# Three loops unrolled: experts, feed-forward and router with another order of work on each engine

**Trace summary.** One profiled execution on the slowest core, in us unless ns is written; L12 is line 12 of the kernel. 1 busy time (PEld: TensorE's weight loads), 2 busy tenths in 40 slices (PEclk: granted clock), 3 DMA queues, 4 the chain that ended last, 5 costly groups with the idle time before them and its releaser, 6 DMA issues. The chain is left out here.

```text
span 3682.6 us, 52617 instructions
## 1 busy us (share of the span) xinstructions
PE 2585.1 (70%) x18246; PEld 1759.9 (48%) x18246; DVE 1986.5 (54%) x4350; ACT 1080.3 (29%) x1867; POOL 1113.3 (30%) x1833
## 2 busy tenths in 40 slices
PE   5588888888885679999966499604766577504766
PEld 2344444444443446666544377304655255204655
DVE  5577777777775356666333556392111476392111
ACT  4111111111112335555423256201111266201111
POOL 1334334333332311111012400103443554103443
PEclk9899999999996879999988689655555599755555
DMA  2434333333321000000000000102332100103332
GB/s 82 95 82 82 82 82 82 82 82 82 81 57 36 9 1 2 2 2 2 2 6 12 6 3 4 47 0 66 66 67 43 36 4 4 47 0 66 66 68 41
DMA packets 228844, 154.68 MB, mean 42 GB/s; under 512 B 119164, under 2 KB 218772, under 8 KB 224532
## 3 DMA queue, kind: packets, MB, share of 16 engines
q1 hardware_dynamic: 203286, 135.06, 16.3%
q0 software_dynamic: 16896, 12.60, 2.5%
q10 hardware_dynamic: 8448, 4.20, 0.4%
HBM read 127.57 MB, written 23.21 MB: 41 GB/s over the span
## 5 line engine op out<-in xcount | busy, mean ns | idle before, releaser
L2266 POOL TENSOR_TENSOR cell1s_keep<-cell1s_S,cell1s_gate 128x256 f32<-128x256 f32 x512 | 315.3, 616 | 617.7 <-DVE cell1s_decay L2291 617.7
L2359 PE MATMUL cell1s_psP<-cell_dm,cell_lhs 104*128 104x256 f32 x1024 | 358.2, 431 | 200.5 <-DVE cell_dm L2299 193.6
L2338 ACT ACTIVATE cell1s_psU<-cell1s_psP 128x256 f32<-128x256 f32 x512 | 188.4, 368 | 838.4 <-PE cell1s_psP L2359 838.4
L2359 PEld LDWEIGHTS cell1s_psP<-cell_dm,cell_lhs 104*128 104x128 f32 x1024 | 152.9, 188 | 405.5 <-DVE cell_dm L2299 371.8
L2305 DVE TENSOR_TENSOR cell1s_wt<-cell1s_psU,cell1s_gate 128x256 f32<-128x256 f32 x512 | 217.4, 425 | 215.2 <-ACT cell1s_psU L2338 215.2
L2347 PE MATMUL cell1s_psR<-cell1s_S,cell1s_lhs 128*72 128x256 f32 x1028 | 308.4, 381 | 15.7 <-POOL cell1s_lhs L2259 14.4
L2354 PE MATMUL cell1s_psP<-cell1s_decay,ident 128*128 128x256 f32 x1024 | 305.4, 380 | 8.3 <-DVE cell1s_decay L2291 8.3
L782 DVE TENSOR_REDUCE cluster_nmax<-cluster_psQ 128x2 f32<-128x512 f32 x256 | 165.0, 687 | 160.4 <-PE cluster_psQ L973 159.5
L2291 DVE TENSOR_TENSOR cell1s_decay<-cell1s_S,cell1s_gate 128x256 f32<-128x256 f32 x512 | 217.4, 425 | 32.9 <-DMA cell1s_gate<-cell_gate 13.0
L2354 PEld LDWEIGHTS cell1s_psP<-cell1s_decay,ident 128*128 128x128 f32 x1024 | 188.9, 188 | 65.9 <-DVE cell1s_decay L2291 14.6
L2299 DVE TENSOR_TENSOR cell_dm<-cell1s_psR,cell1s_mask 40x256 f32<-40x256 f32 x514 | 208.4, 405 | 1.0 <-PE cell1s_psR L2347 0.9
(11 more groups left out here) (477 smaller groups left out, 5541.2 us busy)
## 6 DMA issues: line engine op xcount, KB each, us to landing
cell1s_gate<-cell_gate SPq DMA_DIRECT2D x128, 544.0 KB, 8.6
moe6e_w<-in_m_w SPq DMA_DIRECT2D x48, 256.0 KB, 2.7
moe8e_w<-in_m_w SPq DMA_DIRECT2D x48, 256.0 KB, 2.7
cell_lhs<-cell_kn SPq DMA_DIRECT2D x512, 8.0 KB
cell_dm<-cell_v SPq DMA_DIRECT2D x256, 8.0 KB
moe6e_w<-in_m_w SPq DMA_DIRECT2D x48, 64.0 KB, 2.5
moe8e_w<-in_m_w SPq DMA_DIRECT2D x48, 64.0 KB, 2.5
cell_v<-cell1p_raw SPq DMA_DIRECT2D x8, 256.0 KB, 2.5
```

What stands on the lines that cost most here:

```text
L2266: g.tensor_tensor(half(keep, h).rearrange("p q (n i) -> p q n i", n=BL), half(S, h).rearrange("p q (n i) -> p q n i", n=BL), om.unsqueeze( ...
L2338: nc.scalar.activation(psU[h][:, 0:256], psP[h][:, 0:256], ACT.Tanh).then_inc(u_ready[h], 1)
L2359: nc.tensor.matmul(psP[h][:, 0:256], lhs2[0:DEEP, k % 2, s, h], dm[0:DEEP, k % 2, s, h], start=False, stop=True).then_inc(pre_ready[h], 1)
```

**Starting point.**

| what | value |
|---|---|
| device time, median of 3 | 3681.97 us |
| the profiled execution, its own time | 3684.76 us |
| its span | 3682.6 us |
| TensorE matmul busy | 2585.1 us (70%) |
| VectorE busy | 1986.5 us (54%) |
| ScalarE busy | 1080.3 us (29%) |
| GpSimd busy | 1113.3 us (30%) |

**Task.**

```python
# feed-forward: G = 128, F = 512
h = (x - mu) * rsqrt(var + EPS) * ln_gamma + ln_beta
y = silu(h @ w1 + fc1_bias)
z = y @ w2 + fc2_bias
return residual + 0.5 * z

# experts: E, S, D, M = 48, 4, 128, 128; cap = 128 rows for each expert
vals, idx = top_k((xf @ Wr.T).T, cap)
w = softmax(vals)
xg = xf[idx]
h = gelu(einsum('ecd,esdm->ecsm', xg, W1) + b1)
y = einsum('ecsm,esmk->ecsk', h, W2) + b2          # k = 32 for each of the 4 splits s
out = zeros.at[idx].add(y * w)
```

**Change tried.** All three loops are written out. In the feed-forward, VectorE normalises (one instruction for each tile that subtracts the mean and multiplies by the inverse deviation) and prepares residual and bias ahead; TensorE issues the up projection of chunk c+1 and the turn of c+2 ahead of the down projection of c; GpSimd converts the weights. In the router, VectorE normalises and ScalarE copies the scores. In the experts, the down projection holds the weights (128x32) still and moves the 128 columns of the hidden rows into one of four strips of 32 partitions; ScalarE adds the bias as it copies, and one more transpose turns the result back; weighing runs two experts behind on VectorE; GpSimd reads the row lists in place, without the copy of a column. The gather runs five experts ahead and not four.

```diff
@@ ffn_stage @@
+                def normalise(c):
+                    if c > 1:
+                        dve.wait_ge(xT_ready, c - 1)
+                    for j in range(TPC):
+                        i = c * TPC + j
+                        last = v.tensor_scalar(xn[:, c % 2, j], source[:, i, :], norm.mean[:, i:i + 1],
+                                               inner[:, i:i + 1], ALU.subtract, ALU.mult)
+                    last.then_inc(xn_ready, 1)
...
+                def bias(c):
+                    tiles = slice(c * TPC, (c + 1) * TPC)
+                    if quantised:
+                        dve.wait_ge(res_ready, c + 1)
+                    step(v.tensor_tensor(X[:, tiles, :], X[:, tiles, :],
+                                         b2[:].unsqueeze(1).to_broadcast([P, TPC, D]), ALU.add))
+                    part = res[:, c % 2] if quantised else XA[:, tiles, :]
+                    step(v.tensor_tensor(X[:, tiles, :], X[:, tiles, :], part, ALU.add))
+
+                def update(c):
+                    tiles = slice(c * TPC, (c + 1) * TPC)
+                    dve.wait_ge(z_ready, c + 1)
+                    v.scalar_tensor_tensor(X[:, tiles, :], psZ[:, c % 2], 0.5 if quantised else 1.0, X[:, tiles, :],
+                                           ALU.mult, ALU.add).then_inc(sum_ready, 1)
...
+                for c in range(NC):
+                    if quantised:
+                        residual(c)
+                    bias(c)
+                    if c + 2 < NC:
+                        normalise(c + 2)
+                    if c:
+                        update(c - 1)
+                update(NC - 1)
...
+                act.wait_ge(small, 64)
+                take_x(0)
+                for c in range(NC):
+                    if c + 1 < NC:
+                        take_x(c + 1)
+                    for m in range(FM):
+                        act.wait_ge(a_ready, c * FM + m + 1)
+                        if c > 1 and m == 0:
+                            act.wait_ge(z_ready, c - 1)
+                        nc.scalar.activation(yT[:, c % 2, m], psA[:, m], ACT.Silu if quantised else ACT.Relu,
+                                             bias=b1[:, m:m + 1]).then_inc(y_ready, 1)
...
+                def up(c):
+                    pe.wait_ge(h_ready, c + 1)
+                    for m in range(FM):
+                        if c:
+                            pe.wait_ge(y_ready, (c - 1) * FM + m + 1)
+                        nc.tensor.matmul(psA[:, m], w1[:, m * P:(m + 1) * P], hT[:, c % 2], start=True, stop=True)\
+                            .then_inc(a_ready, 1)
+
+                def down(c):
+                    pe.wait_ge(y_ready, (c + 1) * FM)
+                    if c > 1:
+                        pe.wait_ge(sum_ready, c - 1)
+                    for j in range(TPC):
+                        for m in range(FM):
+                            last = nc.tensor.matmul(psZ[:, c % 2, j], yT[:, c % 2, m, j * P:(j + 1) * P], w2[:, m],
+                                                    start=(m == 0), stop=(m == FM - 1))
+                    last.then_inc(z_ready, 1)
...
+                up(0)
+                turn(1)
+                for c in range(NC):
+                    if c + 1 < NC:
+                        up(c + 1)
+                    if c + 2 < NC:
+                        turn(c + 2)
+                    down(c)
@@ moe_stage, router @@
+                    def take_score(c):
+                        act.wait_ge(s_ready, c + 1)
+                        rows = slice(H1 * (c // 4), H1 * (c // 4) + E)
+                        nc.scalar.activation(score[rows, c % 4 * CW:(c % 4 + 1) * CW], psS[rows, c % 2], ACT.Copy)\
+                            .then_inc(s_copied, 1)
...
+                    for c in range(NC):
+                        if c > 1:
+                            dve.wait_ge(xT_ready, c - 1)
+                            dve.wait_ge(xn_kept[c % 2], 16 * (c // 2))
...
@@ moe_stage, experts @@
+                    def gather(e):
+                        if e >= NB:
+                            pool.wait_ge(g_turned, e - NB + 1)
+                        g.tensor_tensor(carrier[:, 2 * e:2 * e + 1], ident[0:1, 0:1], ident[0:1, 0:1], ALU.mult)
+                        g.indirect_dma_start(out=xg[:, e % NB], out_offset=None, in_=xn_dram[:, :],
+                                             in_offset=bass.IndirectOffsetOnAxis(ap=tok[:, e:e + 1], axis=0))\
+                            .then_inc(gathered[e % NB], 16)
...
+                    for e in range(E):
+                        scatter(e)
+                        if e + FETCH < E:
+                            gather(e + FETCH)
...
+                    def take_y(e):
+                        act.wait_ge(d_ready, e + 1)
+                        nc.scalar.activation(yT[:, e % 2], psD[:, e % 2, 0:P], ACT.Identity, bias=b2[:, e:e + 1])\
+                            .then_inc(d_copied, 1)
+
+                    act.wait_ge(loaded, 32)
+                    take_x(0)
+                    for e in range(E):
+                        if e + 1 < E:
+                            take_x(e + 1)
                         act.wait_ge(pre_ready, e + 1)
-                        nc.scalar.activation(hT[:, q % 2], pre[:, q % 2], ACT.Gelu).then_inc(act_ready, 1)
-                    loop(act, body)
+                        nc.scalar.activation(hT[:, e % 2], pre[:, e % 2], ACT.Gelu).then_inc(act_ready, 1)
+                        if e:
+                            take_y(e - 1)
+                    take_y(E - 1)
...
+                    def weigh(e):
+                        dve.wait_ge(o_ready, e + 1)
+                        if e > 2:
+                            dve.wait_ge(added, 16 * (e - 2))
+                        v.tensor_scalar(y[:, e % 3], psY[:, e % 2, 0:D], wgt[:, e:e + 1], None, ALU.mult)\
+                            .then_inc(y_ready, 1)
...
+                    for e in range(E):
                         dve.wait_ge(h_ready, e + 1)
+                        v.tensor_tensor(pre[:, e % 2], psH[:, e % 2], b1[:, e].unsqueeze(2).to_broadcast([P, S, P]),
+                                        ALU.add).then_inc(pre_ready, 1)
+                        if e > 1:
+                            weigh(e - 2)
+                    weigh(E - 2)
+                    weigh(E - 1)
...
-                    def down(e, q):
+                    def down(e):
                         pe.wait_ge(act_ready, e + 1)
-                        nc.tensor.matmul(psY[:, q % 2, 0:D], ones[:], b2[:, bass.ds(e * D, D)],
-                                         start=True, stop=False)
+                        if e > 1:
+                            pe.wait_ge(d_copied, e - 1)
                         for s in range(S):
-                            last = nc.tensor.matmul(psY[:, q % 2, s * K:(s + 1) * K], hT[:, q % 2, s],
-                                                    w2[:, q, s], start=False, stop=(s == S - 1))
-                        last.then_inc(o_ready, 1)
-
-                    def body(e, q, i):
-                        turn(e + 2, (q + 2) % NB, i + (q + 2) // NB)
-                        up(e + 1, (q + 1) % NB, i + (q + 1) // NB)
-                        down(e, q)
-
-                    turn(0, 0, 0)
-                    turn(1, 1, 0)
-                    up(0, 0, 0)
-                    with pe.Fori(0, E // NB - 1) as i:
-                        for q in range(NB):
-                            body(i * NB + q, q, i)
-                    for e in range(E - NB, E):
+                            last = nc.tensor.matmul(psD[s * K:(s + 1) * K, e % 2, 0:P], w2[:, e % NB, s],
+                                                    hT[:, e % 2, s], start=True, stop=True)
+                        last.then_inc(d_ready, 1)
+
+                    def back(e):
+                        pe.wait_ge(d_copied, e + 1)
+                        if e > 1:
+                            pe.wait_ge(y_ready, e - 1)
+                        nc.tensor.transpose(psY[:, e % 2, 0:D], yT[:, e % 2], ident[:]).then_inc(o_ready, 1)
...
+                    for e in range(E):
                         if e + 2 < E:
-                            turn(e + 2, (e + 2) % NB, (e + 2) // NB)
+                            turn(e + 2)
...
+                            up(e + 1)
+                        if e:
+                            back(e - 1)
+                        down(e)
+                    back(E - 1)
```

More of the change, by code:

```diff
@@ L122 @@
 STAGES = "afbfcmdm"
[L125 to L143, removed]
 AHEAD = 2
@@ L220, in _ @@
                 step = Chain(dve, dve_step)
-                give(dve, x_updated)
+                inner = norm.rboth if quantised else norm.rstd
+                def normalise(c):
[6 more added lines that the diff above has]
+                    last.then_inc(xn_ready, 1)
@@ L222, in _ @@
+                def update(c):
[3 more added lines that the diff above has]
```

(174 more changed lines are left out.)

114 lines of the change are left out of this document (54 added, 60 removed).

**Forecast.** The prediction took a ring of waits in the expert stages as the bound, then TensorE and serial additions. Savings of 214 us (experts), 45 (feed-forward) and 10 (routers, stage ends) made 269 us: 3413 us, range 3345 to 3485.

**Effect.** New time over old: 0.9168, so faster.

The changed kernel takes 3376.39 us (median of 4 runs, 3373.5 to 3381.91) where the kernel before took 3681.87 us beside it: a ratio of 0.9168, 95% interval 0.915 to 0.9186, 305.5 us less. The profiled execution has a span of 3371.3 us against 3682.6 us, 311.3 us less; it splits by stages as follows (a stage runs from the first instruction of its statistics to that of the next; the expert stage from its first up projection).

A forecast was written before the change was run, and what follows sets the result against it.

The forecast's parts named there:

- The ring of VectorE and ScalarE sets 6.78 us an expert: Expert stages before: VectorE weighs expert e before the next bias, ScalarE copies after that gelu; up projection idles 2.02 us.
- The chain of additions to DRAM, 4.2 us, is the next limit: Expert stages after: 3.3 us to landing plus some 0.9 us to the next issue; expected period 4.5 us.
- the 0.9 us from the landing to the next issue: Expert stages: estimated wait until GpSimd issues the next addition, from its 149.3 us of work for 48 experts.
- The gather fits into the landing of an addition: Expert stages: the gather was claimed to fit into an addition's 3.3 us landing, within the 4.2 us chain.
- TensorE is left with 3.85 to 4.55 us an expert: Expert stages: TensorE loses bias matmul (0.79) and old down projection (1.92), gains a transpose (0.45) and strips; gaps come on top.
- The strips were put at 1.0 to 1.9 us, likely 1.2: New down projection: as many columns as an up projection, a quarter of the weights to load.
- the 4.9 us of work before: Expert stage before: TensorE busy 235.6 of 339.6 us at granted clock 0.50, taken as 4.9 us an expert.
- Feed-forward 45 us, routers and stage ends 10 us: Interleaving covers TensorE's waits, 15 us in each of three feed-forward stages; short VectorE instructions replace GpSimd's passes, some 10 us.
- The way to a slower kernel: Expert ring: gelu and biased copy each need a 1.28 us table load, 2.6 us an expert, near 3870 us; slower 0.04.
- The sum, 269 us: Whole kernel: total saving expected from expert stages, feed-forward, and routers with stage ends, giving 3413 us.

**Why the prediction was right, and where its terms were off.**

The main cause of the outcome: in the expert stages, 48 experts twice, an expert went through a closed ring of waits. VectorE weighed an expert's result, which needs its down projection, before it added the bias of the next expert; gelu and the copy of the turned rows came behind that, and the next up projection behind them. The chain of waits of the kernel before shows it once round, 6.60 us from copy to copy (start, duration, what; L576 is the up projection, L582 the bias matmul, L585 the down projection, L557 the weighing, L553 the bias, L541 gelu, L539 the copy):

```profile
3521.18 0.27 ACT moe8e_xgT L539
...
3521.49 2.07 PE moe8e_psH L576 x8
3523.57 0.72 PE moe8e_psY L582 x2
3524.29 1.86 PE moe8e_psY L585 x8
...
3526.26 0.06 DVE moe8e_y L557
...
3526.54 0.68 DVE moe8e_pre L553
...
3527.24 0.04 ACT moe8e_hT L541
...
3527.78 0.27 ACT moe8e_xgT L539
```

The change breaks the ring, and the time from one expert to the next falls from 6.78 to 4.38 us; the expert stages give 230 of the 311 us that the two traces differ by. What shows it: in the kernel before, putting the weighing behind the next expert's bias saves 195.5 us, with the hardware loops (but for six experts on VectorE), the old down projection and all function-table loads still there; in the changed kernel, putting the old order back costs 101.1 us, and the ring can then be read step by step in the chain of waits (5.49 us once round). The order is not the whole of it. TensorE's up and down projection lie on the ring, so the column strips shorten it: with the old order and all else as changed, the two expert stages are 124.6 us shorter than before, with only the order of VectorE mended 203.1 us, with both 230.0 us.

Step by step:

- **The ring of VectorE and ScalarE sets 6.78 us an expert.** Right, as above. Even with the column strips in place the old order holds an expert for 5.5 us.
- **The chain of additions to DRAM, 4.2 us, is the next limit, and the period becomes 4.5 us.** Right in the main: in the changed kernel an addition lands after 3.36 us and the next starts 4.19 us after it; the mean period is 4.38 us. One part of the 4.2 us, the 0.9 us from the landing to the next issue, came near the measured 0.83 us by luck: the work it was taken from, 149.3 us of GpSimd for 48 experts, is 3.1 us an expert and does not give it. The Trainium skill, page "DMA: Bandwidth & Descriptors", section "Rules for kernel authors", says that an accumulating DMA reads its destination and writes it later, so that another access of the same bytes has to wait for its semaphore. The wait in the trace (3.36 us of landing, then the next issue) is the price of that rule.
- **The gather fits into the landing of an addition.** This step missed. GpSimd issues a gather only behind an addition, and TensorE waited for gathers 44 times in the second expert stage, 86.6 us in all. From an addition through the gather behind it, the turn, the up projection, the bias and the weighing to the addition of two experts on it is 8.44 us, 4.22 us an expert, as long as the chain of additions. With the additions spread over two tensors, so that each waits for the one before the last (the second tensor is left out of the result and would still have to be added up), the kernel took 28.9 us less. It did not fall further, as this ring stayed: 8.04 us for two experts, with GpSimd idle for the weighing ahead of 29 of 48 additions.
- **TensorE is left with 3.85 to 4.55 us an expert.** Wrong by size: in the changed kernel one expert's four pieces take 2.99 us from the turn to the end of the strips, at a granted clock of 0.50. (By the prediction's own terms, strips of 1.0 us at the least, the low end would have been 3.65 us.) Two terms were off. The strips were put at 1.0 to 1.9 us, likely 1.2; they take 0.63 us at a granted clock of 0.50, where the old form took 1.84 us and its bias another 0.72. Eight instructions of the up projection, with as many columns, take 2.07 us at that clock, and a single one of either kind lasts 0.42 us, so the strips overlap almost wholly; how much of that is owed to four strips at work at the same time and how much to shorter weight loads (0.14 against 0.33 us) no run separates. The Trainium skill, page "TensorEngine Tiling (Array Packing)", section "Performance Considerations", names this very exchange of the held and the moved operand for 32 columns and four column tiles. The 0.63 us agree with tiles that work at the same time. The other term is the 4.9 us of work before: busy time counts the ends of matmuls that the next one overlaps when there is no pause, and when only VectorE's order was changed, TensorE turned out an expert every 4.54 us without a pause. Neither term moved the time much, for TensorE is not the limit (busy 118 of 209 us): with the old down projection put back alone, the changed kernel took only 19.1 us more. But the forecast period of 4.5 us leaned on this bound, so it is partly luck that it came so near to 4.38 us.
- **Feed-forward 45 us, routers and stage ends 10 us.** The direction was right, both terms were too small: 55.7 us and 22.4 us by the stage starts in the two traces. The mechanism can be read in the last feed-forward, in both traces at a granted clock of 1.00. Before, a chunk took 9.62 us (down projections start at 1994.68 and 2004.30 us), with TensorE idle 0.87 us for the scaled rows and 0.78 us for the function, both on ScalarE. After, it goes from the up projection of one chunk to the down projection of another with no gap in the timeline, one chunk every 7.45 us. Eight times the difference of 2.17 us is 17.4 us a stage; for three stages alike that would be some 52 of the 55.7 us. The 8.4 us that the busy time gave before was more than the work: from 1965 to 1975 us, where its matmuls begin, the granted clock was 0.57, and busy time again counts ends that overlap. Which part of the rest, and of the 22.4 us in the routers, comes from the shorter normalising was not tried.
- **The way to a slower kernel, a table load for gelu and one for the biased copy in each expert.** It did not come: in the trace after, gelu's line has one table load in each expert stage, and the biased copy none. Before, the loop reloaded tables on each of its trips, 28 loads in the two stages; the chain of waits had one of them (1.28 us) on it at a turn of the loop, where one copy came 8.00 us after the last and not 6.60 us. They are a small part of the gain: with only VectorE's order changed, all 28 were still there. The price put on this way was a little off too: 94 times 2.6 us on top of 3682 us, less 45 us, is 3881 us and not 3870.

The sum, 269 us, missed the 305.5 us because all three of its terms, 214, 45 and 10 us, came out larger in the traces (230.0, 55.7 and 22.4 us).

**What to carry to other kernels.**

Follow each engine's own program order before its busy time: an engine that is idle half of the time can hold all others, if it takes the last step of one item before the first step of the next. Moving that one instruction behind its neighbour was worth 195 us here (203.1 us in the two expert stages), more than everything else done in them without it (124.6 us, with the strips that shorten TensorE's work). Two remedies for the same ring did not add up. After such a ring is opened, ask what is next (here TensorE at 4.54 us with its old work, the serial additions at 4.2 us, and a second ring through the gather at 4.0 to 4.2 us): the limits lay so close that each further remedy was worth some 20 to 30 us. And where the chain of waits calls a pause of an engine "issue", read the timeline as well: with the additions spread over two tensors it named VectorE's weighing as what GpSimd waited for in such pauses.

**What the runs showed of the hardware.**

The granted clock did not follow TensorE's busy share. In the kernel with only VectorE's order changed, TensorE was busy 219.84 of 226 us and the granted clock stayed at 0.50, the lower level of 1.2 GHz; in the changed kernel it was busy 120.58 of 216 us, with 44 waits for gathers of 2.0 us in the mean, and the mean grant was 0.67, so part of the stretch ran at the upper level of 2.4 GHz. The column strips are not the answer by themselves: with the old order put back in the changed kernel, TensorE was busy 154.80 of 258 us with the same strips, and the grant stayed at 0.50. What decides stays open. A sum that lets a busier TensorE earn a faster clock would have been misled here.
